# Gated cross-attention and mixture of experts on one core: a new TensorE order around the values, a wide router product, the residual added on TensorE, and fillers on two queues

**Profile.** The page is one execution under the profiler, slowest core; times in us unless marked ns, Lnnn a source line. Parts: engine busy times, 40 slices in busy tenths (PEclk is TensorE's granted clock), DMA queues, the critical chain, the costliest instruction groups (busy, mean ns, idle before and its releaser), DMA issues.

```text
span 489.5 us, 10749 instructions
## 1 busy us (share of the span) xinstructions
PE 440.3 (90%) x2509; PEld 364.5 (74%) x2510; DVE 208.2 (43%) x570; ACT 198.7 (41%) x389; POOL 221.6 (45%) x178
## 2 busy tenths in 40 slices
PE   7999797787709999999999999999999999999960
PEld 7666565575307888888888888888888888888850
DVE  3555535445801434444443534444344343444430
ACT  2476543320013733463473373346325634632310
POOL 4046572764400851295196196119512942951211
PEclk9988677755857999999999999999999999999996
DMA  8930030321851361145146136114611551121121
GB/s 291 398 138 23 21 111 23 112 80 56 285 203 27 110 194 33 22 133 179 33 116 195 33 108 204 23 32 118 193 33 22 165 157 23 22 33 34 26 34 11
DMA packets 22840, 49.65 MB, mean 101 GB/s; under 512 B 2656, under 2 KB 17184, under 8 KB 19616
## 3 DMA queue, kind: packets, MB, share of 16 engines
q1 hardware_dynamic: 9728, 33.88, 19.7%
q0 software_dynamic: 6432, 8.85, 10.1%
q10 hardware_dynamic: 6656, 6.65, 4.9%
HBM read 38.43 MB, written 12.17 MB: 103 GB/s over the span
## 4 chain that ended last, share of the span: by engine, by line
PE 79%; DVE 5%; DMA 3%; issue 3%; SPq 3%; POOL 2%; ACT 1%; POOLq 0%; ACTq 0%; DVEq 0%
PE sc L846 19%; PE att L866 19%; PE misc L846 10%; PE qbank L846 10%; PE pT L856 6%; PE sc L707 4%; DMA x<-in_x 2%; PE att L745 2%; PE misc L724 2%; PE pT L715 2%; PE att L830 2%; PE att L747 2%; POOL rows_scratch L390 1%; PE qbank L696 1%; SPq L320 1%
## 5 line engine op out<-in xcount | busy, mean ns | idle before, releaser
L866 PE MATMUL att<-dn,hT 128*128 x816 | 113.8, 289 | 1.4 <-DVE hT L1181 1.4
L866 PEld LDWEIGHTS att<-dn,hT 128*128 128x128 f32 x816 | 101.4, 189 | 1.9 <-issue 1.9
L846 PE MATMUL sc<-gu,xT 128*128 x408 | 102.5, 400 | 0.0
L846 PEld LDWEIGHTS sc<-gu,xT 128*128 128x128 f32 x408 | 74.3, 189 | 14.3
L846 PE MATMUL misc<-gu,xT 128*128 x204 | 81.5, 400 | 2.0 <-ACT xT L584 1.6
L846 PE MATMUL qbank<-gu,xT 128*128 x204 | 81.5, 400 | 0.0
L345 POOL TENSOR_TENSOR gu<-wraw,gu 128x2048 f32 x14 | 67.9, 5110 | 30.0 <-ACT gu L490 30.0
L415 POOL CAST idx_s<-xT_all 128x1 int32 x34 | 9.6, 282 | 137.1 <-DVE xT_all L1203 131.4
L419 POOL DMA_INDIRECT out<-xT_all,idx_s x34 | 53.3, 1569 | 27.9 <-POOL idx_s L415 27.9
L1177 DVE TENSOR_TENSOR xT_all<-xT_all,sc 128x512 f32<-128x512 f32 x34 | 23.4, 689 | 89.0 <-ACT xT_all L591 89.0
L1177 DVE TENSOR_TENSOR xT_all<-xT_all,qbank 128x512 f32<-128x512 f32 x34 | 23.4, 689 | 66.9 <-ACT xT_all L591 66.9
(11 more groups left out here) (141 smaller groups left out, 497.5 us busy)
## 6 DMA issues: line engine op xcount, KB each, us to landing
wraw<-in_gu SPq DMA_DIRECT2D x16, 1024.0 KB, 5.4
wraw<-in_dn SPq DMA_DIRECT2D x8, 1024.0 KB, 5.1
xT_all<-rows_scratch ACTq DMA_DIRECT2D x38, 134.0 KB, 2.1
x<-in_x SPq DMA_DIRECT2D x8, 268.0 KB, 11.1
xT_all<-in_xT SPq DMA_DIRECT2D x4, 512.0 KB, 11.2
out<-x SPq DMA_DIRECT2D x8, 256.0 KB
rows_scratch<-in_x SPq DMA_DIRECT2D x8, 134.0 KB, 5.2
area<-in_ctxT ACTq DMA_DIRECT2D x2, 360.0 KB, 8.3
```

What stands on the lines that cost most here:

```text
L846: mm = nc.tensor.matmul(bank[2 * hf + n][:, :], xT[:, par, xp, k, :], gu_part(where, wp, k * 2 * I + col, HALF), start=(k == 0 and xp == 0 ...
L866: mm = nc.tensor.matmul(bank[6][:, 0:D], hT[:, hf, hp, j * P:(j + 1) * P], dn_part(where, wp, (hf * JH + j) * D, D), start=(hf == 0 and j ...
```

**Starting point.**

- time, median of 3 runs: 489.72 us (488.97 to 492.34)
- the profiled execution's own time / its span: 491.36 us / 489.5 us
- granted TensorE clock, mean: 0.910
- busy: PE, PEld, DVE, ACT, POOL: 440.3, 364.5, 208.2, 198.7, 221.6 us
- 40 to 130 us: PE busy of 90 us: 76.75 us, granted clock 0.50 to 0.77 by stretches of 15 us
- 130 to 145 us: PE busy of 15 us: 2.55 us, granted clock 0.68
- 200 to 489 us: PE busy of 289 us: 273.11 us, granted clock 0.98

**Reference program.**

```python
# B, S, D = 8, 256, 256; 120 context rows; 16 query heads, 4 key heads, 16 wide; 8 experts, 2 per token, 1024 wide
def xattn(q, kv, Wq, Wk, Wv, Wo):                  # q = layernorm(x)
    qh, kh = rope(heads(q @ Wq)), rope(heads(kv @ Wk))
    attn = softmax(qh @ kh.T / 4.0)                # 4 groups of queries share a key head
    return (attn @ heads(kv @ Wv)).mean(groups) @ Wo
def ffn(x):                                        # x = layernorm(x)
    w, idx = top_k(softmax(x @ gate_w.T), 2)
    w = w / w.sum(-1)
    return sum(w_e * ((silu(x @ Wg_e.T) * (x @ Wu_e.T)) @ Wd_e.T) for e in idx)
x = x + tanh(g_xattn) * xattn(layernorm(x), ctx, Wq, Wk, Wv, Wo)
x = x + tanh(g_ffn) * ffn(layernorm(x))
```

**Modification.**

- TensorE's order: in an iteration the scores and the transposes of the next and this batch go ahead of the transposes of the values of the last one, and the value products of a tile come between the two tiles' projections. The ranks follow an iteration later, in another PSUM bank, and VectorE's program is reordered to match.
- The router product: instead of two narrow products per tile (8 columns, the tokens as weights), the 8 router columns are the weights and 256 tokens stream through; the result joins the transposed values and passes through an identity block in the output weights.
- The residual: a product of x with the identity accumulates onto the projection in PSUM, and ScalarE copies the sum into x. VectorE's addition is gone.
- The fillers: four are issued by SyncE, four by ScalarE's queue. The second expert's pieces are loaded behind batches 3, 4 and 5 instead of 4, 5 and 6, and GpSimd releases their buffers earlier.
- The start: the order of the first loads, of the key, value and query projections and of the first layernorm's moments changes; the groups of key batches are 1, 3 and 4 instead of 2, 3 and 3.

```diff
 SETS = ((0, 1), (2, 3), (4,), (5,), (6,), (7,))
-KEYS = ((0, 2), (2, 5), (5, 8))
+KEYS = ((0, 1), (1, 4), (4, 8))
 
 OT_AT = TB * OW
-RANK_AT = OT_AT + S
+RANK_AT = KVH * A
+KO = KVH * HD + E
 WOG_AT = 160
 
 
...
@@ -282,8 +283,8 @@
         def _(sp):
             sp.dma_start(kvw[:, :], kvw_d).then_inc(wkv_in, 16)
             sp.dma_start(heads[:, :], wq_d).then_inc(wq_in, 16)
+            load_xT(sp, 0)
             load_x(sp, 0)
-            load_xT(sp, 0)
             load_x(sp, 1)
             load_xT(sp, 1)
 
...
@@ -312,11 +313,11 @@
             for b in range(B):
                 sp.wait_ge(x2_ready, b + 1)
                 sp.dma_start(out_v[:, TB * b:TB * b + TB, :], x[:, TB * b:TB * b + TB, 0:D]).then_inc(out_init, 16)
-                if 4 <= b <= 6:
-                    load_piece(b - 1)
+                if 3 <= b <= 5:
+                    load_piece(b)
 
             sp.wait_ge(ends_ready, 1)
-            for e in range(E):
+            for e in range(E // 2):
                 end = sp.value_load(ends_i[0:1, e:e + 1], min_val=0, max_val=REGION - P)
                 sp.dma_start(rows_d[bass.ds(end, P), :], x_d[T:T + P, :]).then_inc(fill_rest if e else fill_first, 16)
             for q in range(6, 3 * E):
...
@@ -400,13 +401,14 @@
                     score_scale(t + 2, 2)
                 if t in (1, 2):
                     split_low_first(t)
+                if t == 2:
+                    pool.wait_ge(w_lo_first, 3 * (PIECE // CHUNK))
+                    pool.sem_inc(w_lo, 3)
                 for b in range(B):
                     if SETS[SET_OF[b]][-1] + 2 == t:
                         send_rows(b)
                 if t - 1 in ENDS:
                     second_norm(ENDS[t - 1])
-            pool.wait_ge(w_lo_first, 3 * (PIECE // CHUNK))
-            pool.sem_inc(w_lo, 3)
             send_rows(B - 1)
 
             def scatter(n, r):
...
@@ -476,9 +478,9 @@
 
             load_ctx(0)
             act.dma_start(const[:, 0:EARLY_CONST], const_d[:, 0:EARLY_CONST]).then_inc(const_in, 16)
+            act.dma_start(woT[:, :, :], woT_d).then_inc(woT_in, 16)
+            act.dma_start(wo[:, :], wo_d).then_inc(wo_in, 16)
             load_ctx(1)
-            act.dma_start(wo[:, 0:D], wo_d).then_inc(wo_in, 16)
-            act.dma_start(woT[:, :, :], woT_d).then_inc(woT_in, 16)
             load_ctx(2)
             act.wait_ge(wkv_in, 16)
             nc.scalar.activation(tg[:, :], gates, ACT.Tanh).then_inc(tanh_ready, 1)
...
@@ -529,6 +531,11 @@
                     act.wait_ge(att_psum, b)
                 nc.scalar.activation(oT[:, :], oT_ps, ACT.Copy).then_inc(oT_ready, 1)
 
+            def keep_sum(b):
+                act.wait_ge(att_psum, b + 1)
+                act.wait_ge(top_done, b + 1)
+                nc.scalar.activation(x[:, TB * b:TB * b + TB, 0:D], att[:, :, 0:D], ACT.Copy).then_inc(x2_ready, 1)
+
             def second_odds(g):
                 act.wait_ge(gap_ready, g + 1)
                 act.wait_ge(rstd2_ready, 2 * SETS[g][0] + len(SETS[g]))
...
@@ -537,22 +544,23 @@
                 ins.then_inc(odds_ready, 1)
 
             place_keys(0)
-            copy_v(1, 0, 2, pT[0:A, 0, 0:2 * KVH * HD])
-            copy_v(2, 2, B, pT[0:A, 1, 0:(B - 2) * KVH * HD])
             exponentials(0, 0)
             exponentials(0, 1)
+            copy_v(1, 0, B, pT[0:A, 1, 0:B * KVH * HD])
             place_keys(1)
             for t in range(B + 1):
+                if t < B:
+                    copy_pT(t, 0)
                 if t >= 1:
                     copy_oT(t - 1)
-                if t < B:
-                    copy_pT(t, 0)
                 if t - 2 in ENDS:
                     second_odds(ENDS[t - 2])
+                if t < B:
+                    copy_pT(t, 1)
                 if t + 1 < B:
                     exponentials(t + 1, 0)
-                if t < B:
-                    copy_pT(t, 1)
+                if t >= 1:
+                    keep_sum(t - 1)
                 if t + 1 < B:
                     exponentials(t + 1, 1)
                 if t == 0:
...
@@ -621,6 +629,10 @@
                 refill(s + 4, par)
                 end_pieces(s)
 
+            act.wait_ge(ends_ready, 1)
+            for e in range(E // 2, E):
+                end = act.value_load(ends_i[0:1, e:e + 1], min_val=0, max_val=REGION - P)
+                act.dma_start(rows_d[bass.ds(end, P), :], x_d[T:T + P, :]).then_inc(fill_rest, 16)
             act.wait_ge(scattered, 16 * 2 * NT)
             act.wait_ge(fill_first, 16)
             act.dma_start(xg[:, 0, :], rows_d[0:P, :]).then_inc(x_loaded[0], 16)
...
@@ -715,24 +727,27 @@
                     mm = nc.tensor.transpose(pT[0:A, j, P * hh:P * (hh + 1)], probs[:, b % 2, j, hh, :], ident)
                 mm.then_inc(pT_psum, 1)
 
-            def mix_values(b):
+            def mix_values(b, j):
                 if b >= 1:
                     pe.wait_ge(oT_ready, b)
-                for j in range(TB):
-                    pe.wait_ge(pT_copied, TB * b + j + 1)
-                    for hh in range(KVH):
-                        mm = nc.tensor.matmul(o_ps[:, j, hh, :], probsT[:, hh, P * j:P * (j + 1)], v[:, b, hh, :],
-                                              start=True, stop=True)
-                mm.then_inc(o_psum, 1)
+                pe.wait_ge(pT_copied, TB * b + j + 1)
+                for hh in range(KVH):
+                    mm = nc.tensor.matmul(o_ps[:, j, hh, :], probsT[:, hh, P * j:P * (j + 1)], v[:, b, hh, :],
+                                          start=True, stop=True)
+                if j == TB - 1:
+                    mm.then_inc(o_psum, 1)
 
             def transpose_o(b):
                 pe.wait_ge(on_ready, b + 1)
+                for k in range(KC):
+                    nc.tensor.matmul(misc[KVH * HD:KO, OT_AT:OT_AT + S], gc[:, k, :], xT_all[:, k, S * b:S * (b + 1)],
+                                     start=(k == 0), stop=(k == KC - 1))
                 for j in range(TB):
-                    mm = nc.tensor.transpose(oT_ps[:, P * j:P * (j + 1)], on[:, j, :, :].rearrange("p h d -> p (h d)"),
-                                             ident)
+                    mm = nc.tensor.transpose(misc[0:KVH * HD, OT_AT + P * j:OT_AT + P * (j + 1)],
+                                             on[:, j, :, :].rearrange("p h d -> p (h d)"), ident)
                 mm.then_inc(oT_psum, 1)
 
-            def attend(b):
+            def attend(b, j):
 
                 pe.wait_ge(oT_ready, b + 1)
                 if b == 0:
...
@@ -740,13 +755,12 @@
                     pe.wait_ge(wo_ready, 2)
                 else:
                     pe.wait_ge(x2_ready, b)
-                for j in range(TB):
-                    at = TB * b + j
-                    nc.tensor.matmul(att[:, j, 0:D + E], oT[:, P * j:P * (j + 1)], wo[:, :], start=True, stop=False)
-                    for k in range(KC):
-                        mm = nc.tensor.matmul(att[:, j, D:D + E], xT_all[:, k, P * at:P * (at + 1)], gc[:, k, :],
-                                              start=False, stop=(k == KC - 1))
-                mm.then_inc(att_psum, 1)
+                if j == 0:
+                    pe.wait_ge(x_in[b], 16)
+                nc.tensor.matmul(att[:, j, 0:D + E], oT[:, P * j:P * (j + 1)], wo[:, :], start=True, stop=False)
+                mm = nc.tensor.matmul(att[:, j, 0:D], ident, x[:, TB * b + j, 0:D], start=False, stop=True)
+                if j == TB - 1:
+                    mm.then_inc(att_psum, 1)
 
             def ranks(g):
 
...
@@ -755,8 +769,7 @@
                 wide = n + (z == NT)
                 if g >= 1:
                     pe.wait_ge(slot_ready, g)
-                else:
-                    pe.wait_ge(fills, 4)
+                pe.wait_ge(exp_done, TB * min(SETS[g][-1] + 3, B) - 1)
                 out = rank_ps[:, 0:wide, :].rearrange("p t e -> p (t e)")
                 nc.tensor.matmul(out, ones_bf[:, :], base_bf[:, :, :].broadcast_to([P, wide, E]), start=True, stop=False)
                 for t in range(a):
...
@@ -792,34 +804,37 @@
             mm.then_inc(wog_psum, 1)
             scores(0, 0)
             scores(0, 1)
-            pe.wait_ge(ctx_in[1], 16)
+            project_keys(1, att[:, 0, :], att[:, 1, :])
             pe.wait_ge(ctx_in[2], 16)
-            project_values(2, B, pT[0:A, 1, :])
-            project_keys(1, att[:, 0, :], att[:, 1, :])
+            project_values(0, B, pT[0:A, 1, :])
+            project_q(1)
             pe.wait_ge(const_in, 16)
-            pe.wait_ge(v_ready, 2)
             for t in range(B + 1):
-                if t >= 1:
-                    transpose_o(t - 1)
                 if t + 1 < B:
                     scores(t + 1, 0)
+                if t - 2 in ENDS:
+                    ranks(ENDS[t - 2])
                 if t < B:
                     transpose_probs(t, 0)
                 if t + 1 < B:
                     scores(t + 1, 1)
+                if t >= 1:
```

(92 more changed lines are left out.)

**Effect.** Run time went down by 2.7%.

The changed kernel takes 477.5 us (median of 4 runs, 476.47 to 479.11) against 490.73 us for the kernel before (the three runs of 489.72 us and a fourth): a ratio of 0.9734, 95% interval 0.9685 to 0.9783, 13.2 us less. The profiled execution took 476.47 us, its span is 474.7 us and its mean granted clock 0.953.

A forecast was written before the change was run, and what follows sets the result against it. Before the expert loop a chain through TensorE, VectorE and finally DMA queues was taken to bound, the unedited loop TensorE. Sum: 489.7 - 8 - 8 - 1 - 1.5 = 471.2; predicted 471 us, 461 to 481.

The forecast's parts named there:

- main term: End of routing, from known ranges to first expert product: 23.56 us falls to some 15.5, about 8 us saved.
- term of the kernel's start: Start of the kernel, before the batches: the freed start gives about 1 us.
- order term: Batches before the loop: hiding TensorE's 2.39 us wait, less two identity products, gives 1 us net per batch, 8 in all.
- The clock at the loop's start: TensorE idling less before the expert loop gives 1 to 2 us more; 1.5 us in the sum.
- strongest way to a slower kernel: Batches: added products and ScalarE's wait cost over 2 us each beyond the gain, last scatter late: about 497 us; slower 0.03.

**Why the prediction was right, and where its terms were off.**

The forecast was 471 us (461 to 481) from 489.7, faster; measured were 477.5 us, 13.2 us faster than the 490.73 us of the kernel before. Direction, range and the main term held; the sum came out 6.5 us too low, 1.0 us of it because the kernel before was itself measured that much slower, and the term of the kernel's start had the wrong sign.

**The main cause of the measured gain is the end of routing, and it was sized right.** The forecast gave it 8 us, on the argument that three 1 MB weight pieces stood ahead of the fillers (the eight blocks of zero rows) on SyncE's queue and ahead of the last scattered rows in the DMA engines. The time from the known ranges, where each expert's rows end, to the first expert product fell from 23.56 to 14.81 us, 8.75 us. The end's edits alone, put into the kernel before, gave 7.0 us (483.74 us) and the same end, 14.90 us. Its larger half is the pieces: with them late again and all else changed the kernel took 483.75 us, 6.25 us more, and the first gather left 10.11 us after the last rows were sent, not 2.74. What kept them late was the release of their buffers: SyncE's queue waited 36.4 us for it in the kernel before. What the earlier batch adds to the earlier release was not run by itself. With all eight fillers on one queue it took 480.38 us, 2.9 us more, and the first product came 2.30 us later behind the ranges. The Trainium skill, "DMA: Bandwidth & Descriptors", section "Issuing engines are not separate DMA queues", says that DMAs of all issuing engines share the same 16 DMA engines, so that a second issuer saves issuing time alone. The traces agree: one queue issued the eight fillers in 10.12 us, two issued four each in 4.47 and 4.42 side by side, and with the pieces late the second queue did not spare the rows their 10.11 us.

**The order was worth about what was forecast net, but not by the path that was forecast.** The forecast was 1 us net per batch, 8 us in all, from hiding TensorE's wait for the normalised values (2.39 us in one batch) against the added identity products. The seven steps from the first batch's choice of experts to the last one's became 6.58 us shorter, 0.94 us each, and the stretch from there to the ranges 0.74. The waits for those values, 11.8 us in all, are gone. But others came in their place, 8.2 us for VectorE's choice and 6.1 us for ScalarE's copy, and over the seven steps TensorE stood idle for 13.26 us where it had been 12.48. What became shorter is its work: 61.92 us busy instead of 69.28, identity products included, at a granted clock of 0.87 instead of 0.69; the same 24 records of the scores took 12.8 us where they had taken 19.4. With the end's edits alone, in the old order, the clock of these steps is 0.69 as before, and in the traces with the new order 0.78 to 0.90, so it rose with the order; which part of it raised the clock no run separates. The forecast's order term is waits hidden less products added, with no gain of clock in it; that its 8 us came out so nearly is in that respect luck.

Two costs took back as much again. The first was not forecast: GpSimd splits a weight piece for 4.94 us before it makes the second norm, ScalarE's odds (the weights of the chosen experts) wait 4.93 us for that norm, the copy for the value products stands behind the odds in ScalarE's program, TensorE waits 3.44 us, and its granted clock from 60 to 70 us reads 0.66 instead of 1.00. With that norm ahead of the split the kernel took 472.08 us, 5.4 us less than the change. The second was in the forecast as a cost, but not measured by itself: the residual on TensorE. With VectorE adding it again, without identity products and ScalarE's copy, the kernel took 474.29 us, 3.2 us less than the change; the two together cost 0.65 us in each of the seven steps and give back 0.77 at the end. This part of the change by itself makes the kernel slower. The wide router product and the rest of the order were not run by themselves.

**The start is the term that failed.** The forecast had "the freed start of the kernel gives about 1" us, without a row for it. The first batch's router operation came 2.46 us later instead (39.42 us, not 36.96), some 3.5 us away from the forecast. Some 1 us of such a difference is scatter: the operation stood at 36.96 and 37.91 us in the two traces with the old start and at 38.51 to 39.58 in the six with the new one. The sign holds in all of them. The changed kernel does begin its first scores earlier (12.94 us, not 13.88), but its second batch's scores wait 1.03 us for ScalarE's placing of the second key group, which now holds that batch, and stand behind query projections that came later before. By the third batch's scores most of that is made up, and the delay arises behind them, first in the kernel before, then in the changed one:

```profile
30.43 1.81 PE L707 MATMUL sc<-gu,qrot 128*128 128x480 f32 x2
...
34.34 0.71 PE L745 MATMUL att<-wo,oT 64*128 64x264 f32 x2
```

```profile
30.84 1.05 PE L719 MATMUL sc<-gu,qrot 128*128 128x480 f32 x2
...
36.47 0.71 PE L760 MATMUL att<-wo,oT 72*128 72x264 f32 x2 [0.60 <-ACT oT L532]
```

The scores are 0.41 us later, the first projection 2.13. In the new order the transposes of the first batch's values come behind these scores, TensorE waits 0.92 us for the values and the projection 0.60 us for ScalarE's copy; and ScalarE comes to that copy only after placing the third key group, now of four batches (2.44 us, from 31.29 us), and after its share of a weight piece (1.91 us). How much of the 2.46 us is the cut of the key groups and how much the order was not run by itself and stays open.

**The clock at the loop's start.** A TensorE that idles less before the loop was to give 1 to 2 us more. In the changed kernel's trace the loop is 1.19 us shorter, 341.84 against 343.03 us from the first product to the end of the span, but in the traces of the six variants that were run it is 342.6 to 343.1 us. That gain isn't shown.

The forecast's strongest way to a slower kernel, a dearer batch because of the added products and ScalarE's wait for VectorE's choice, was real in kind (0.65 us per step, with ScalarE's copies waiting 12.6 us in all for that choice) but not in size.

**What to carry to other kernels.**

Look at what stands ahead of a short, urgent transfer, on its queue and in the DMA engines both: here releasing the buffers of three weight pieces earlier and loading them one batch earlier was worth 6.25 us, and spreading the small transfers over two queues 2.9 us. A queue that waits for one release holds everything behind it. When a reordering takes away a visible wait, follow the engines that run in program order behind it, since the next wait may come from one whose work is not urgent at all (a weight split ahead of a norm, 5.4 us). Compare the engine's idle time and its clock over the whole stretch before saying what a new order gave: here the idle time stayed (12.48 and 13.26 us) and the work became shorter. And run an addition that moves to another engine by itself: here, with the copy that it needs, it cost 3.2 us.

**What the runs showed that was not expected.**

- Rows scattered by GpSimd let the next gather go 2.74 us after the last send where only the fillers went out beside them, and only after 10.11 us with three 1 MB loads, three output writes and fillers in flight.
- One wait of 3.44 us on TensorE cost more than itself: the granted clock of the following 10 us read 0.66 instead of 1.00, and the two batches around it took 25.53 us instead of 18.48; the whole gain of removing its cause was 5.4 us.
- With its eight columns as weights and 256 tokens streaming, the router product was only a little cheaper than with the tokens as weights: 1.03 us per batch against twice 0.61, in batches whose projections took 0.71 us in either kernel.
